# Moving the attention mask from TensorE's products to VectorE's copy out of PSUM, and the shift to GpSimd, in another order of work

## What was changed

The mask products and their two tables go. The scores are written without accumulation, 64 keys wide for every window. The first window of a batch has no window before it: it now takes keys 0 to 63, its own first, with the 32 foreign ones masked, and its values are read from `v` in place of the zeroed part of `v_late`. VectorE adds a float32 mask while it copies the bank to SBUF (`add_mask`), then takes the maximum there; GpSimd adds the negated maximum in place (`shift`). The lists of all engines are in another order.

```diff
-                for par in range(2 if part == 0 else 0):
-                    rows = slice(64 * par, 64 * par + 64)
-                    mm(PS[par][:, :], mask_rows[rows, :], mask_q[rows, :], start=True, stop=False, skip_group_check=True)
...
                                 lo = max(w - 1, 0) * WIN
-                                n = (w + 1) * WIN - lo
-                                end = (2 * j + side + 1) * KW
-                                last = mm(PS[par][32 * u:32 * u + 32, end - n:end],
-                                          qk_t[r:r + 64, 0, hh, w * WIN:(w + 1) * WIN], qk_t[r:r + 64, 1, hh, lo:lo + n],
-                                          start=False, stop=(j == GH - 1 and side == 1 and u == 3), skip_group_check=True)
+                                c = (2 * j + side) * KW
+                                last = mm(PS[par][32 * u:32 * u + 32, c:c + KW],
+                                          qk_t[r:r + 64, 0, hh, w * WIN:(w + 1) * WIN], qk_t[r:r + 64, 1, hh, lo:lo + KW],
+                                          start=True, stop=True, skip_group_check=True)
...
-            def lowest(s, k):
-
+            def add_mask(s, k):
                 half, par = divmod(k, 2)
                 dve.wait_ge(s_scores, at(2, s, half))
-                nc.vector.tensor_reduce(negm[:, k, :, :], blocks(PS[par]), AX.X, ALU.max, negate=True).then_inc(s_negm, 1)
-
-            def shift(s, k):
-                dve.wait_ge(s_negm, at(4, s, k))
                 if live(s - 1):
                     dve.wait_ge(s_turned, at(NG, s, k) - NG)
-                tt(probs_of(k), blocks(PS[k % 2]), negm[:, k, :, :].unsqueeze(3).broadcast_to([P, GH, 2, KW]),
-                   ALU.add).then_inc(s_shifted, 1)
+                tt(probs_of(k), blocks(PS[par]), mask[:, :, :].unsqueeze(1).broadcast_to([P, GH, 2, KW]),
+                   ALU.add).then_inc(s_masked, 1)
+
+            def lowest(s, k):
+                dve.wait_ge(s_masked, at(4, s, k))
+                nc.vector.tensor_reduce(negm[:, k, :, :], probs_of(k), AX.X, ALU.max, negate=True).then_inc(s_negm, 1)
...
+            def shift(s, k):
+                pool.wait_ge(s_negm, at(4, s, k))
+                pr = probs_of(k)
+                tt(pr, pr, negm[:, k, :, :].unsqueeze(3).broadcast_to([P, GH, 2, KW]), ALU.add).then_inc(s_shifted, 1)
```

More of the change, by code:

```diff
@@ L8 @@
 F32 = mybir.dt.float32
-BF16 = mybir.dt.bfloat16
 ALU = mybir.AluOpType
@@ L40, in build @@
     with ctx:
-        ctx.enter_context(nc.allow_low_precision(reason="the mask added to the scores is bf16"))
         def sb(name, shape, dt=F32):
@@ L58, in build @@
         ident = sb("ident", [P, P])
-        mask_rows = sb("mask_rows", [P, P], BF16)
         mean_w = sb("mean_w", [P, P])
@@ L63, in build @@
         rot = sb("rot", [P, 2, NT, 4 * DH])
-        mask_q = sb("mask_q", [P, CH], BF16)
+        mask = sb("mask", [P, 2, KW])
         minus_half = sb("minus_half", [P, 8])
@@ L124, in build @@
         s_negm = sem("negm_ready")
+        s_masked = sem("scores_masked")
         s_shifted = sem("scores_shifted")
@@ L193, in window @@
             return 4 * (u // 2) + 2 * side + u % 2
[L195 to L205, removed]
+        USES = [("turn", 3, 2, 0), ("weigh", 3, 3, 4), ("turn", 4, 2, 1), ("project", 2, 1, 0),
+                ("turn_o", 1, 3, 6), ("project", 3, 1, 1), ("scores", 0, 2, 2), ("turn_o", 2, 3, 7),
+                ("turn_o", 3, 3, 6), ("turn", 5, 2, 0), ("turn", 6, 2, 1), ("project", 4, 1, 0),
+                ("out", 0, 3, 7), ("project", 5, 1, 1), ("turn", 7, 2, 0), ("project", 6, 1, 1),
+                ("center", 0, 3, 6), ("final", 0, 4, 7), ("project", 7, 1, 0), ("scores", 1, 2, 2),
+                ("project", 8, 1, 1), ("turn_probs", 0, 2, 0), ("project", 9, 1, 1), ("turn_probs", 1, 2, 0),
+                ("project", 10, 1, 1), ("project", 11, 1, 0), ("gates", 0, 3, 7), ("weigh", 0, 2, 4),
+                ("turn_probs", 2, 2, 1), ("project", 0, 0, 0), ("third", 0, 3, 6), ("turn", 0, 1, 1),
+                ("weigh", 1, 2, 4), ("values", 0, 3, 7), ("turn", 1, 1, 0), ("project", 1, 0, 1),
+                ("weigh", 2, 2, 4), ("turn_o", 0, 2, 6), ("turn_probs", 3, 2, 0), ("contract", 0, 3, 7),
+                ("turn", 2, 1, 1)]
         LAST_LAG = 4
@@ L292, in entry_loads @@
             load(ident[:, :], a["ident"], e_xq)
-            load(mask_rows[:, :], a["mask_rows"], s_const)
-            load(mask_q[:, :], a["mask_q"], s_const)
+            load(mask[:, :, :], a["mask"], s_const)
             load(rot_base[:, :, :], a["rot_base"], s_const)
@@ L303, in entry_more_loads @@
             load(w_e[XK][0:DC, :], a["xwk"], e_ctx)
-        C_LOADS = 3 * 16
+        C_LOADS = 2 * 16
         def entry_tensor(pe):
@@ L598, in entry_gpsimd @@
             nc.gpsimd.memset(v[:, :, :, :].rearrange("p a t (h e) -> p (a t h) e", e=VW)[:, :, DH:VW], 1.0).then_inc(s_zero, 1)
-            nc.gpsimd.memset(v_late[0:WIN, :, 0, :], 0.0).then_inc(s_zero, 1)
             pool.wait_ge(s_zero, ZEROED)
@@ L628, in entry_gpsimd @@
             pool.wait_ge(e_kept, 2 * B)
-        ZEROED = 4
+        ZEROED = 3
         block = ctx.enter_context(nc.Block())
@@ L705, in step @@
                 go(next_bias, i, 4)
+                go(next_projections, i, 1, 1)
                 go(next_projections, i, 1, 2)
@@ L711, in step @@
                 go(late_values, i, 1)
+                go(next_expand, i, 3)
                 go(next_projections, i, 0, 0)
-                go(next_expand, i, 3)
-                go(next_projections, i, 0, 1)
                 go(next_contract, i, 3)
@@ L742, in free_bank @@
                 elif user == "scores":
-                    pe.wait_ge(s_shifted, at(4, p, 2 * j + 1))
+                    pe.wait_ge(s_masked, at(4, p, 2 * j + 1))
                 elif user == "turn_probs":
@@ L837, in weigh @@
                         for u in range(4):
-                            keys = (v_late, v)[u % 2][r:r + 64, batch(s) % 2, u // 2, h * VW:(h + 1) * VW]
+                            late = u % 2 == 0 and (side, u) != (0, 0)
+                            keys = (v_late if late else v)[r:r + 64, batch(s) % 2, u // 2, h * VW:(h + 1) * VW]
                             last = mm(PO[32 * u:32 * u + 32, side, j * VW:(j + 1) * VW],
@@ L946, in step @@
             def step(i):
+                go(turn, i, 2, 3)
+                go(weigh, i, 3, 3)
                 go(turn, i, 2, 4)
+                go(project, i, 1, 2)
+                go(turn_o, i, 3, 1)
+                go(project, i, 1, 3)
+                go(scores, i, 2, 0)
+                go(turn_o, i, 3, 2)
+                go(turn_o, i, 3, 3)
                 go(turn, i, 2, 5)
-                go(weigh, i, 3, 3)
+                go(scores, i, 2, 1)
                 go(turn, i, 2, 6)
+                go(project, i, 1, 4)
+                go(out, i, 3, 0)
+                go(project, i, 1, 5)
+                go(out, i, 3, 1)
                 go(turn, i, 2, 7)
[L952 to L957, removed]
                 go(project, i, 1, 6)
-                go(out, i, 3, 1)
+                go(center, i, 3)
+                finish(final_center, i, 4)
                 go(project, i, 1, 7)
                 go(scores, i, 2, 2)
-                go(center, i, 3)
-                finish(final_center, i, 4)
+                go(variance, i, 3)
+                finish(final_variance, i, 4)
                 go(project, i, 1, 8)
@@ L966, in step @@
                 go(turn_probs, i, 2, 0)
-                go(variance, i, 3)
-                finish(final_variance, i, 4)
                 go(project, i, 1, 9)
-                go(project, i, 1, 10)
                 go(spread, i, 3)
@@ L973, in step @@
                 go(turn_probs, i, 2, 1)
+                go(project, i, 1, 10)
                 go(project, i, 1, 11)
+                go(gates, i, 3)
                 go(weigh, i, 2, 0)
@@ L977, in step @@
                 go(project, i, 0, 0)
+                go(third, i, 3)
                 go(turn, i, 1, 0)
-                go(gates, i, 3)
                 go(weigh, i, 2, 1)
+                go(values, i, 3)
                 go(turn, i, 1, 1)
                 go(project, i, 0, 1)
-                go(values, i, 3)
                 go(weigh, i, 2, 2)
[L985 to L990, removed]
                 go(turn_o, i, 2, 0)
-                go(scores, i, 1, 1)
                 go(turn_probs, i, 2, 3)
                 go(contract, i, 3)
+                go(turn, i, 1, 2)
             entry_tensor(pe)
@@ L1088, in step @@
             def step(i):
+                go(keep_probs, i, 3, 3)
+                go(keep_turned, i, 2, 2)
+                go(keep_turned, i, 2, 3)
+                go(keep_turned, i, 2, 4)
+                go(square, i, 1, 2)
+                go(keep_o, i, 3, 1)
                 go(square, i, 1, 3)
-                go(keep_probs, i, 3, 3)
-                go(keep_turned, i, 2, 4)
+                go(keep_o, i, 3, 2)
```

(80 more changed lines are left out.)

## The program it belongs to

```python
bk2, bv2 = look(bk), look(bv)             # each window sees the one before it and itself: 64 keys
mask = (it < jb) | (it > jb + w) | (jb == -1)
sim = jnp.einsum('bhwie,bhwje->bhwij', bq, bk2) * QK_SCALE
sim = jnp.where(mask, -jnp.finfo(sim.dtype).max, sim)
attn = jax.nn.softmax(sim, -1)
out = jnp.einsum('bhwij,bhwje->bhwie', attn, bv2)
```

## Baseline

| | before |
|---|---|
| device time, median of 3 runs | 936.9 us (935.75 to 937.07) |
| profiled execution | 934.99 us, span 933.2 us |
| TensorE busy | 888.9 us (95%) |
| VectorE busy | 748.1 us (80%) |
| ScalarE busy | 564.4 us (60%) |
| GpSimd busy | 468.7 us (50%) |
| mean granted TensorE clock | 0.986 of full speed |

### Its profile

The page is one execution under the profiler, slowest core; times in us unless marked ns, Lnnn a source line. Parts: engine busy times, 40 slices in busy tenths (PEclk is TensorE's granted clock), DMA queues, the critical chain, the costliest instruction groups (busy, mean ns, idle before and its releaser), DMA issues.

```text
span 933.2 us, 36495 instructions
## 1 busy us (share of the span) xinstructions
PE 888.9 (95%) x15804; PEld 613.4 (66%) x15804; DVE 748.1 (80%) x1558; ACT 564.4 (60%) x1033; POOL 468.7 (50%) x440
## 2 busy tenths in 40 slices
PE   8776899999999999999999999999999999999985
PEld 5632467677677677667667667767767667767764
DVE  4466888888888898898898888888888888888542
ACT  3323557667666656666666765765765766766652
POOL 0147546537536636636735735744744754654400
PEclk9789999999999999999999999999999999999997
DMA  5101102201202201202210211210211210210100
GB/s 166 52 0 42 42 2 79 79 3 43 80 11 82 77 4 41 81 26 67 77 32 24 73 47 54 66 42 25 67 54 36 66 42 25 67 43 2 48 9 11
DMA packets 27327, 44.07 MB, mean 47 GB/s; under 512 B 4480, under 2 KB 15936, under 8 KB 27168
## 3 DMA queue, kind: packets, MB, share of 16 engines
q1 hardware_dynamic: 26480, 41.49, 15.5%
q10 hardware_dynamic: 688, 0.25, 0.1%
HBM read 18.84 MB, written 0.52 MB: 21 GB/s over the span
## 4 chain that ended last, share of the span: by engine, by line
PE 90%; DVE 3%; issue 3%; ACT 2%; POOL 2%; DMA 0%; POOLq 0%; SPq 0%; DVEq 0%
PE front L777 27%; PE front L784 10%; PE back L863 9%; PE scores L807 8%; PE weighed L839 8%; PE back L891 6%; PE front L820 5%; PE back L850 4%; PE back L943 3%; PE scores L796 2%; PE back L870 2%; PE back L884 1%; PE back L876 1%; DVE rope_b L1163 1%; DVE rope L1159 1%
## 5 line engine op out<-in xcount | busy, mean ns | idle before, releaser
L1343 POOL TENSOR_TENSOR rope<-rope,rope_b 128x512 f32<-128x512 f32 x192 | 242.0, 1278 | 126.2 <-DVE rope_b L1163 126.1
L777 PE MATMUL front<-wqkv,xk 128*128 128x512 f32 x576 | 296.6, 611 | 9.2 <-DVE rope_b L1163 6.6
L1351 POOL TENSOR_TENSOR rope<-rope,rnorm 128x512 f32<-128x512 f32 x192 | 195.6, 1047 | 65.5 <-DVE rnorm L1186 65.5
L1010 ACT ACTIVATE sq<-front 128x512 f32<-128x512 f32 x192 | 114.4, 596 | 121.7 <-PE front L777 119.3
L1159 DVE TENSOR_TENSOR rope<-front,rot 128x512 f32<-128x512 f32 x192 | 132.4, 690 | 65.0 <-ACT sq L1010 63.7
L1027 ACT COPY qk_t<-front 128x512 f32<-128x512 f32 x192 | 108.1, 589 | 78.2 <-PE front L784 78.2
L1163 DVE TENSOR_TENSOR rope_b<-front,rot 128x512 f32<-128x512 f32 x192 | 130.5, 680 | 0.0
L777 PEld LDWEIGHTS front<-wqkv,xk 128*128 128x128 f32 x576 | 96.4, 191 | 51.0 <-issue 30.1
L1140 DVE TENSOR_REDUCE ssq<-sq 128x8 f32<-128x512 f32 x192 | 127.8, 676 | 0.7
L1364 POOL TENSOR_TENSOR rstd<-var,minus_half 128x2 f32<-128x2 f32 x24 | 17.0, 708 | 207.1 <-DVE var L1225 207.1
L784 PE MATMUL front<-ident,rope 128*128 128x128 f32 x768 | 111.9, 278 | 7.6 <-DVE rope_b L1163 3.2
(11 more groups left out here) (213 smaller groups left out, 1288.9 us busy)
## 6 DMA issues: line engine op xcount, KB each, us to landing
v_late<-v SPq DMA_DIRECT2D x48, 390.0 KB, 3.7
wqkv<-in_wqkv SPq DMA_DIRECT2D x36, 256.0 KB, 2.8
v_late<-v SPq DMA_DIRECT2D x24, 130.0 KB, 3.6
wo<-in_wo SPq DMA_DIRECT2D x6, 512.0 KB, 3.9
w<-in_w SPq DMA_DIRECT2D x6, 341.0 KB, 3.9
w<-in_w SPq DMA_DIRECT2D x6, 192.0 KB, 2.5
qk_scale<-in_qk_scale SPq DMA_DIRECT2D x6, 128.0 KB, 3.8
o_t<-in_x_nb SPq DMA_DIRECT2D x2, 256.0 KB, 3.9
```

The source lines that it names most:

```text
L777: mm(bank[:, :], xk[:, b, t * P:(t + 1) * P], wqkv[:, c * CH:(c + 1) * CH], start=True, stop=True).then_inc(s_proj, 1)
L1010: fn(sq[:, n % 4, :], bank_of("project", n)[:, :], ACT.Square).then_inc(s_sq, 1)
L1343: tt(ch, ch, rope_b[:, n % 4, :], ALU.add).then_inc(s_radd, 1)
L1351: tt(ch3, ch3, rnorm[:, t, c * HC:(c + 1) * HC].unsqueeze(2).broadcast_to([P, HC, DH]), ALU.mult).then_inc(s_rope, 1)
```

## A guess before measuring

The prediction took TensorE to bound the kernel: 936.9 - 18.7 (mask products) + 1.5 (drain) + 0.5 (wider window) = 920.2 us. With score banks free sooner it forecast 920 us, range 913 to 931.

## Timing with the edit

About level: a run takes 0.36% more time than it did.

| | before | after |
|---|---|---|
| device time, median of 20 runs | 936.6 us (934.5 to 940.3) | 938.5 us (936.6 to 946.6) |
| ratio, after over before | | 1.0036 (1.0019 to 1.0052) |
| profiled span | 933.2 us | 936.0 us |
| TensorE busy | 888.9 us | 884.4 us |
| VectorE busy | 748.1 us | 783.0 us |

A forecast was written before the change was run, and what follows sets the result against it.

The forecast's parts named there:

- TensorE fills the pass before: TensorE, 400 to 800 us: busy for all 400 us, so only work taken from it shortens the pass, about 34 us.
- The products are worth their busy time, 18.7 us: TensorE's 96 mask products: nothing after them could hide them, so removal saves their full busy time, 18.7 us.
- The wider window is nearly free: Window 0's products, 32 columns wider in 768 of 6144 instructions: expected 0, at most about 3 us; 0.5 us in the sum.
- VectorE swaps like for like: VectorE's softmax work: addition from PSUM stays about 682 ns; the maximum, 681 ns before, compares with 676 ns reading SBUF.
- A softmax quarter gets some 0.7 us longer, and the end of the kernel shows 1 to 2 us of it: Softmax quarters: about 0.7 us longer, hidden by the order in the steady part; only the final drain shows 1 to 2 us.
- The 1.5 us in the sum: The drain at the kernel's end: longer softmax quarters add 1.5 us to the forecast time.
- GpSimd's 100 us of shifts are off the path: GpSimd: 96 added shifts of 1047 ns raise its busy time from 469 to some 570 us without lengthening the path.
- The rest of the reordering is neutral: The engines' instruction lists: the remaining changes of order were taken to neither cost nor save time.
- The way to a slower time that the prediction named: GpSimd's queued shifts delay normalised rope or probabilities; TensorE waits 1 us a pass, 24 us in all: 944 us; slower 0.08.

The follow-up runs named there:

- the kernel with the shift on VectorE: The changed kernel with the shift alone moved from GpSimd back to VectorE, each right behind its maximum; 988.4 us (987.0 to 989.6).

## Afterwards

### Why the prediction was wrong

The forecast was 920 us with 913 to 931; measured were 938.5 us against 936.6. The main cause: VectorE's small steps of the reciprocal square root (0.22 us each) wait for the 128 x 512 instruction that GpSimd is running, and the new order put a shift and two rotation sums of GpSimd right over them. The chain that starts behind TensorE's products for the feed-forward's normalisation, runs over these steps and GpSimd's first normalisation of q and k, and ends at TensorE's first turn of them became 6.45 us, while TensorE has 6.20 us of other work there. With nothing but the two sums moved ahead on GpSimd, the changed kernel took 925.8 us; with two unused sums of the same length (1.27 us) put over the steps as well it took 937.8 us, and with unused sums of 1.02 us 924.5 us.

- **TensorE fills the pass before.** Right. In the stretch from 400 to 800 us it was busy throughout, and without the mask products, its own order and its shift on VectorE kept and no mask applied, the kernel before fell from 937.0 to 922.3 us.
- **The products are worth their busy time, 18.7 us.** Right in kind, too large. They cost 14.7 us. The two products of a half took 0.39 us of busy time but moved the chain by 0.32 us, since the first score product starts before the second mask product has ended; 48 pairs of 0.32 us are 15.4 us.
- **The wider window is nearly free.** Right: 0.9 us more busy time on the score products.
- **VectorE swaps like for like.** Right for the operations named: 684 ns for the addition, 676 ns for the maximum. Wrong for the engine: it was 34.9 us busier, 34.1 us of it by waits inside the small steps. Their groups' means went from 221 and 222 to 545 and 523 ns, that of the third from 513 to 225 ns, and the second integer step's from 195 to 610 ns.
- **A softmax quarter gets some 0.7 us longer, and the end of the kernel shows 1 to 2 us of it.** The terms named give 1.04 us and not 0.7: an addition of 682 ns comes in, and the shift goes from 682 to 1043 ns. The 1.5 us in the sum were not seen: from the start of the last score product to the end of the span it was 43.6 us before and 42.1 us after.
- **GpSimd's 100 us of shifts are off the path.** This is the step that failed. The duration was right (1043 ns each, 100.1 us in all), and GpSimd had the time: 60% busy. But its instructions hold up VectorE's while they run, so what counted was when they run. The kernel before already showed it in one line, a mean of 513 ns for a step beside 221 and 222 for its neighbours of the same size.
- **The rest of the reordering is neutral.** This failed with it. The third shift waits for its maximum at the head of GpSimd's list, and the two sums behind it, ready before, were pushed onto the small steps. Without that meeting the change gives 925.8 us, 3.5 us more than the kernel before without products. In the pass there is 0.04 us of it (33.78 against 33.74 us), about 1 us in all; where the rest lies was not tried.
- **The way to a slower time that the prediction named**, that shifts queued in order hold up the normalised rope by 1 us a pass and give 944 us, pointed at the right engine. The mechanism was another: no work was late in GpSimd's list that TensorE needed, the list met VectorE's steps. And its price is about half: 34.25 us a pass in place of 33.78 us, of which 0.25 us is the wait and 0.22 us that the first turn after a wait took 0.66 us in the chain and not 0.44.

By parts, in medians, the products took 14.7 us off, the rest of the change with the steps short put 3.5 us back (922.3 to 925.8), and the long steps with what came beside them 12.7 us (925.8 to 938.5). From the first of TensorE's centring products (two a pass, ahead of the feed-forward) to the last, the profiled executions took 776.3 us with the change and 766.9 us with the two sums early, so 9.4 of the 12.7 us lie there, and they are the long steps': with the two sums early and long unused sums it was 776.3 us again. The remainder is mixed with the filling of the pipeline and the clock. The changed kernel's first centring product started at 138.7 us against 132.4 us with the sums early. Its first projection began 1.5 us later, after entry code that the sums don't touch, and from 50 to 83 us the granted clock was 0.79 against 0.90, that is, more of that stretch at 1.2 and less at 2.4 GHz. With the short unused sums, which cost nothing in the steady part, the clock there was 0.79 too and that product started at 137.2 us; so most of the 6.3 us is not the long steps.

The same holds for the 0.36% between the two kernels. From the first centring product to the last the kernel before took 778.3 us, so there the changed kernel was 2.0 us faster. It lost more ahead of it: the first centring product came at 138.7 us in place of 133.6. At the same mean granted clock, 0.977, seven runs of the kernel before took 939.7 to 940.7 us and eight of the changed kernel 937.0 to 938.8. Why the changed kernel's runs had the lower clock (0.963 to 0.979, against 0.975 to 0.986 in the runs of the kernel before that list it) was not tried.

The Trainium skill, page "SBUF — State Buffer", section "Who interferes with whom", states that a VectorE instruction with two SBUF inputs contends with a GpSimd instruction that reads SBUF, and that whoever comes first keeps the shared port for the whole instruction. The trace agrees: a step that started at 523.25 us during a GpSimd sum took 1.22 us and ended with it, while the maximum, with one SBUF input, took 676 ns beside GpSimd as well as without it.

### What to carry to other kernels

Before work is moved to an engine that is half idle, look for a neighbour that it blocks: small instructions whose mean is far above that of twins of the same size show it, and a timeline of the two engines shows that they end together. Place the moved work where the other engine has nothing that matters, and keep an instruction that waits from standing ahead of ready ones, because the ready ones are released in a burst later. A chain beside a full engine costs nothing until it is longer than that engine's other work, and past this point it costs in full and a restart on top of it (here 0.25 us too long cost 0.47 us a pass), so measure the other work (here 6.20 us) before calling a delay harmless.

### What the runs showed of the hardware

- A step over 128 x 64 elements on VectorE (two SBUF inputs) took 0.22 to 0.23 us with GpSimd idle and 1.20 to 1.22 us when GpSimd ran a series of sums of 1.27 us; with sums of 1.02 us it took 0.96 to 0.99 us. Larger VectorE instructions that read PSUM, and the reductions, kept their 0.68 us; the shift on VectorE, with both operands in SBUF, took 0.69 us at the median and up to 1.28 us.
- Steps with one tensor input wait as well: `minus_half_ssq` took 1.21 us in the mean in the kernel with the shift on VectorE, and 0.19 us elsewhere; an integer step of 0.19 us took 0.60 us under GpSimd's shift.
- Not every GpSimd instruction held a step up: in the kernel before, a step that started at 516.77 us, during a GpSimd instruction over 128 x 2 elements (516.20 to 516.91 us), took 0.22 us.
- A GpSimd sum of 128 x 512 took 1.27 us from two different tiles, 1.02 us of one tile with itself, and 1.04 us with a small broadcast second operand.
- Moving two GpSimd instructions of 1.27 us to a time in which no small step ran changed VectorE's busy time from 783 to 741 us, with the same instructions: the busy time of VectorE contains its waits for GpSimd.
